# Turning the normalised context earlier in three attention phases of a two-layer transformer kernel

**Trace summary.** One profiled execution on the slowest core, in us unless ns is written; L12 is line 12 of the kernel. 1 busy time (PEld: TensorE's weight loads), 2 busy tenths in 40 slices (PEclk: granted clock), 3 DMA queues, 4 the chain that ended last, 5 costly groups with the idle time before them and its releaser, 6 DMA issues. The chain is left out here.

```text
span 3991.9 us, 98866 instructions
## 1 busy us (share of the span) xinstructions
PE 3305.0 (83%) x32004; PEld 2841.8 (71%) x32005; DVE 2522.3 (63%) x5692; ACT 1700.9 (43%) x3522; POOL 1556.5 (39%) x3040
## 2 busy tenths in 40 slices
PE   5989964599899993788885689888888883779999
PEld 4777753499799992667674477777777773779998
DVE  5777759644344443777774577777777776944444
ACT  3565540133333331555553355555555551023333
POOL 3444426165233325667652334343434334201110
PEclk8999985599999996999998799999999996579999
DMA  5666635354222225788763354555444543423332
GB/s 131 167 161 164 166 107 168 89 111 115 68 76 76 76 70 137 183 189 196 190 167 102 94 130 128 131 128 127 129 124 126 131 127 104 133 79 95 94 94 85
DMA packets 711486, 495.69 MB, mean 124 GB/s; under 512 B 85081, under 2 KB 690137, under 8 KB 711145
## 3 DMA queue, kind: packets, MB, share of 16 engines
q1 hardware_dynamic: 674969, 438.57, 41.8%
q0 software_dynamic: 36176, 52.66, 5.3%
HBM read 192.79 MB, written 93.46 MB: 72 GB/s over the span
## 5 line engine op out<-in xcount | busy, mean ns | idle before, releaser
L1567 DVE TENSOR_TENSOR experts_xT_lo<-experts_PX,experts_xT_hi 128x256 fp32r<-128x256 f32 x264 | 112.1, 425 | 479.5 <-ACT experts_xT_hi L1549 479.5
L523 ACT ACTIVATE mha_probs<-mha_ST 128x512 f32<-128x512 f32 x512 | 303.9, 594 | 255.2 <-PE mha_ST L391 253.4
L1544 ACT ACTIVATE experts_hid<-experts_PH 128x512 f32<-128x512 f32 x264 | 157.9, 598 | 560.3 <-PE experts_PH L1504 560.3
L523 ACT ACTIVATE xattn_probs<-xattn_ST 128x512 f32<-128x512 f32 x512 | 302.9, 592 | 185.5 <-PE xattn_ST L391 185.2
L681 DVE TENSOR_REDUCE xattn_nmax<-xattn_S 128x4 f32<-128x512 f32 x512 | 344.4, 679 | 12.4 <-PE xattn_S L379 12.4
L681 DVE TENSOR_REDUCE mha_nmax<-mha_S 128x4 f32<-128x512 f32 x512 | 340.0, 680 | 5.9 <-PE mha_S L379 5.8
L1528 PE MATMUL experts_PY<-experts_wd_hi,experts_hT_hi 128*128 x1056 | 318.9, 302 | 0.1
L1528 PE MATMUL experts_PY<-experts_wd_lo,experts_hT_hi 128*128 x1056 | 297.5, 282 | 0.0
L1528 PE MATMUL experts_PY<-experts_wd_hi,experts_hT_lo 128*128 x1056 | 297.0, 281 | 0.0
L379 PE MATMUL mha_S<-mha_ks,mha_qs 96*128 96x128 bf16 x2048 | 207.5, 225 | 22.6 <-DMA mha_ks<-mha_k_parts 18.1
L1504 PE MATMUL experts_PH<-experts_wu_hi,experts_xT_hi 128*128 x528 | 211.6, 401 | 5.1 <-DVE experts_xT_lo L1567 5.1
(11 more groups left out here) (300 smaller groups left out, 10411.0 us busy)
## 6 DMA issues: line engine op xcount, KB each, us to landing
xattn_qs<-xattn_q_parts SPq DMA_DIRECT2D x384, 128.0 KB, 2.6
xattn_ks<-xattn_k_parts SPq DMA_DIRECT2D x384, 128.0 KB, 2.5
mha_qs<-mha_q_parts SPq DMA_DIRECT2D x384, 128.0 KB, 2.5
mha_ks<-mha_k_parts SPq DMA_DIRECT2D x384, 128.0 KB, 2.5
expert_rows_scratch<-experts_y_out SPq DMA_DIRECT2D x136, 128.0 KB, 1.9
xattn_ctx_in<-in_ctx SPq DMA_DIRECT2D x32, 512.0 KB, 5.3
x_scratch<-xattn_y_out SPq DMA_DIRECT2D x128, 128.0 KB, 2.6
route_x_in<-x_scratch SPq DMA_DIRECT2D x32, 512.0 KB, 4.6
```

The costliest lines, as they stand in the source:

```text
L523: act.activation(probs[:, i % 2, HB * j:HB * j + HB, :].rearrange("p h q -> p (h q)"), ST[j % 2][:, :], ACT.Exp, scale=float(HD) ** -0.5). ...
L1544: act.activation(hid[:, i % 2, :], PH[i % 2][:, :], ACT.Gelu).then_inc(gelu_done, 1)
L1567: dve.tensor_tensor(xT_lo[:, k, :, :].rearrange("p c t -> p (c t)"), PX[k][:, 0:D], xT_hi[:, k, :, :].rearrange("p c t -> p (c t)"), ALU.s ...
```

**Timings so far.**

- median of 3 runs: 3995.26 us (3986.84 to 3999.74)
- profiled execution: own time / span: 3993.69 us / 3991.9 us
- TensorE busy: 3305.0 us, 83% of the span
- VectorE busy: 2522.3 us, 63%
- ScalarE busy: 1700.9 us, 43%
- GpSimd busy: 1556.5 us, 39%
- mean granted TensorE clock: 0.906
- turned scores (L391) waiting for the DMA of mT: xattn / mha: 3.3 us / 1.0 us
- transposes of o_un (L433) waiting for y_bias (L706): xattn / mha: 28.1 us / 20.0 us

**Reference program.**

```python
q, k, v = query @ Wq.T + bq, key @ Wk.T + bk, value @ Wv.T + bv   # 16 heads of 16
scores = jnp.einsum('bqhd,bkhd->bhqk', q, k) / np.sqrt(HEAD_DIM)
probs = jax.nn.softmax(scores, axis=-1)
out = jnp.einsum('bhqk,bkhd->bqhd', probs, v).reshape(B, -1, EMBED_DIM)
return out @ Wo.T + bo
...
x = x + L0_xattn(layernorm(x), ctx)
x = x + L0_ffn(layernorm(x))        # 8 experts, two a token, and a shared one
x = x + L1_xattn(layernorm(x), ctx)
x = x + L1_ffn(x)                   # two gated attentions, then routed experts
```

**Modification.** In TensorE's program the two transposes of the normalised context leave step 2 and come right behind the transpose of the maximum in step 1, and their wait for the maximum's copy goes. The maximum's transpose writes columns 256 to 319 of X in place of 0 to 63. In ScalarE's program the copy of the maximum waits for the context's transposes as well, and the rounding copy oT_hi follows it in step 1, ahead of the third exp; the copy of the weighed outputs (o_un) is then alone behind the third exp. VectorE's program is unchanged.

```diff
--- before.py
+++ after.py
@@ -407,8 +407,6 @@
 
                     d = i - 2
                     wait(pe, o_tok_done, ub(1, d + 1))
-                    if ub_valid(i + 1):
-                        wait(pe, mT_done, ub(1, i + 2))
                     for c in range(KC):
                         last = pe.transpose(X[:, c * P:(c + 1) * P], o_tok[:, 8 * c:8 * c + 8, :].rearrange("p h d -> p (h d)"), ident[:, :])
                     last.then_inc(oT_ready, 1)
@@ -421,8 +419,6 @@
                             scores(i + 2, j)
                         if ub_valid(i):
                             scores_turned(i, j)
-                        if j == 2 and ub_valid(d) and r not in (1, 2):
-                            turn_normalised(i)
                         if j == 0 and ub_valid(d):
                             wait(pe, o_un_done, ub(1, d + 1))
 
@@ -439,9 +435,8 @@
                             wait(pe, mpart_done, ub(4, i + 2))
                             wait(pe, mT_done, ub(1, i + 1))
                             wait_apart(pe, o_tok_done, ub(1, d + 1), pe_passed)
-                            pe.transpose(X[:, 0:P // 2].bitcast(BF16), mparts[:, (i + 1) % 2, :], identb[:, :]).then_inc(mT_ready, 1)
-                        if j == 2 and ub_valid(d) and r in (1, 2):
-
+                            pe.transpose(X[:, D:D + P // 2].bitcast(BF16), mparts[:, (i + 1) % 2, :], identb[:, :]).then_inc(mT_ready, 1)
+                        if j == 1 and ub_valid(d):
                             turn_normalised(i)
                         if r == 0:
                             if j == 0 and v_late:
@@ -522,19 +517,21 @@
                                 wait(act, pv_done, ub(1, i - 1))
                             act.activation(probs[:, i % 2, HB * j:HB * j + HB, :].rearrange("p h q -> p (h q)"), ST[j % 2][:, :], ACT.Exp,
                                            scale=float(HD) ** -0.5).then_inc(exp_done, 1)
+                        if j == 1 and ub_valid(i + 1):
+                            wait(act, mT_ready, ub(1, i + 2))
+                            if ub_valid(i - 2):
+
+                                wait(act, oT_ready, ub(1, i - 1))
+                            wait(act, negmax_stacked[(i + 1) % 2], 16 * ((i + 1) // 2))
+                            act.activation(mT[:, (i + 1) % 2, :], X[0:PARTS * H, D:D + P // 2].bitcast(BF16), ACT.Copy).then_inc(mT_done, 1)
+                        if j == 1 and ub_valid(i - 2):
+                            wait(act, oT_ready, ub(1, i - 1))
+                            act.activation(oT_hi[:, :, :].rearrange("p c t -> p (c t)"), X[:, 0:D], ACT.Copy).then_inc(oT_hi_done, 1)
                         if j == 2 and ub_valid(i - 1):
                             wait(act, pv_done, ub(1, i))
 
                             wait(act, o_turned, ub(1, i - 1))
                             act.activation(o_un[:, :, :].rearrange("p c t -> p (c t)"), PO[:, :, :].rearrange("p c t -> p (c t)"), ACT.Copy).then_inc(o_un_done, 1)
-                        if j == 2 and ub_valid(i - 2):
-                            wait(act, oT_ready, ub(1, i - 1))
-                            act.activation(oT_hi[:, :, :].rearrange("p c t -> p (c t)"), X[:, 0:D], ACT.Copy).then_inc(oT_hi_done, 1)
-                        if j == 1 and ub_valid(i + 1):
-                            wait(act, mT_ready, ub(1, i + 2))
-
-                            wait(act, negmax_stacked[(i + 1) % 2], 16 * ((i + 1) // 2))
-                            act.activation(mT[:, (i + 1) % 2, :], X[0:PARTS * H, 0:P // 2].bitcast(BF16), ACT.Copy).then_inc(mT_done, 1)
                         if r == 0:
 
                             if U == 1 and j < KC:
```

**Estimate beforehand.** TensorE was taken to set the pace in the attention phases, waiting most for oT_lo where the change acts. 64 us won less some 20 us left about 45 us: 3995 - 45 = 3950 us, range 3915 to 3984 us.

**Outcome.** Faster: a run takes 0.84% less time than it did.

| | before | after |
|---|---|---|
| median of five runs | 3993.54 us (3986.84 to 3999.74) | 3959.74 us (3951.19 to 3965.62) |
| ratio, 95% interval | | 0.9916 (0.9896 to 0.9937) |
| profiled execution, span | 3991.9 us | 3963.3 us |

The kernel became 33.8 us faster. The two profiled spans differ by 28.6 us.

What follows compares the result with a forecast made beforehand.

Steps and rivals of the forecast that it cites:

- which wait pays: Attention phases, output product: the gain is VectorE's idle time ahead of oT_lo (135.3 us), not TensorE's whole 132.3 us wait.
- the won wait: Output product in attention: 121 bodies where TensorE waits for oT_lo, times 0.53 us of VectorE's idle time, 64 us.
- what comes back: Attention phases: some 20 us taken off, for third scores up to 0.2 us later and the next wait, y_bias.
- The strongest way to the other side: Turned scores: later maximum's copy and third exp delay them 0.3 us in 256 bodies, 77 us; 4027 us; slower, chance 0.07.

**Why the prediction was right.**

**The main cause, in two parts.** TensorE's output product needs oT_lo, which VectorE makes from ScalarE's rounding copy of the context, and that copy stood behind the third exp and the copy of the weighed outputs. TensorE's two transposes of the context, for their part, waited for ScalarE's copy of the maximum. Moving the transposes and the rounding copy together did away with both. The weight-load rows of TensorE, whose busy time stayed at 2841.8 us, give one sum. Their wait for oT_lo fell from 158.2 to 116.4 us (on the matmul rows from 132.3 to 91.2), and their idle time ahead of the two transposes from 38.5 to 4.4 us: 41.8 + 34.1 = 75.9 us. Their idle time in all fell by 28.6 us, which is the whole difference of the two traced executions, so 47.3 us came back in other places. The medians differ by 33.8 us.

Neither half does it alone. With only the two copies of ScalarE exchanged the kernel took 3978.85 us, with the rounding copy ahead of the third exp under TensorE's old order 3982.22 us, and with TensorE's new order alone 4037.24 us, against 3991 to 3994 us before and 3959.74 us with both. What TensorE's half is worth depends on where the rounding copy stands: it made the kernel 43.5 us slower with the copy behind both others, changed it by 5.8 us, within the intervals, with the copy between them, and made it 22.5 us faster with the copy ahead of both (these two kernels were measured on different chips; their ratios to the kernel before are 0.9984 and 0.9916).

**Right: which wait pays.** The prediction said that VectorE's idle time ahead of oT_lo (135.3 us) would nearly vanish, and it fell to 15.8 us. It said that the gain is this idle time of VectorE and not TensorE's whole wait, since VectorE must first be done with the third maximum. The trace after the change shows that: of the 91.2 us that TensorE still waits for oT_lo on the matmul rows, 82.1 are in bodies where VectorE came to oT_lo straight from a maximum. In the gated phase TensorE's wait fell from 73.7 to 67.3 us only. The forecast that the maximum's copy would come 0.3 us later also held: it starts 0.54 us behind the start of the maximum's transpose, where it was 0.27 (medians over all bodies).

**Mis-sized: the won wait.** The term was the 121 bodies in which TensorE waited times VectorE's mean idle time of 0.53 us, 64 us. Measured were 41.1 us. The mean was taken over both kinds of phase: in cross attention 68 x 0.62 (79.2 / 128) = 42 us would have been near the measured 34.7 us, but in the gated phase 53 x 0.44 (56.1 / 128) = 23 us stands against 6.4 us. In the trace before, VectorE did not wait for ScalarE at all in 28 of those 53 bodies, and they hold 50.6 of the 73.7 us; it came from a maximum there. In cross attention it did not wait in 6 of 68.

**Mis-sized: what comes back.** The prediction took off 20 us, partly for TensorE's wait for VectorE's y_bias. That wait did not grow (48.1 to 46.6 us). On the matmul rows 43.2 us came back, of which 16.4 us in the turned scores' wait for the maximum's DMA (4.3 to 20.7 us), which the prediction had called off the path. The later copy and the shorter bodies seem to share in it. With the later copy but slower bodies this wait was 9.6 us (TensorE's new order alone, 4037.24 us) and 10.9 us (rounding copy between the other two, 3973.08 us). With the early copy but short bodies (rounding copy ahead of the third exp, TensorE as before, a traced execution of 3966.0 us) it was 8.4 us. How much time an earlier copy would save stays open.

**Missed: a wait that the change takes out.** The prediction said "No work is added or removed on any engine", and counted TensorE's move as a delay of up to 0.2 us and no gain. But the transposes of the kernel before waited for the copy of the maximum, and the change takes this wait out. The description of the change names this wait, but the sum had no term for it. In the trace before, the load for the transposes starts 0.11 us after the end of that copy in 231 of 256 bodies, and where the copy had ended 0.24 us or more earlier (19 bodies) there is no idle time ahead of it. The idle time was 38.5, 37.6 and 38.0 us in the three kernels with TensorE's old order, and 5.6, 5.2 and 4.4 us in the three with the new one. With ScalarE's new order, but the transposes between the third scores and the third turned scores and waiting for the copy, it was 76.2 us and the kernel took 4006.45 us.

So the total came out in part by luck. The mechanism that the prediction named is worth some 15 us when only the two copies of ScalarE are exchanged (14.9 us), and a gain that it had not seen, 34 us of the load's idle time, covered a won wait and a return that were both mis-sized.

**The strongest way to the other side** (a later copy of the maximum and a later third exp delay the turned scores, 4027 us) came about in the whole change only in small, as the 16.4 us more that the turned scores wait. The kernel with TensorE's new order alone took 4037.24 us, near that figure, but for another reason: there the turned scores' wait rose by 5.3 us, while TensorE's wait for oT_lo rose by 59.9 us, as the rounding copy was left behind the third exp and the copy of the outputs, and each product came later (0.22 us in the body looked at).

**What to carry to other kernels.**

Follow a late operand back on the engine that makes it, in that engine's order. If it stands behind an instruction that itself waits for the bottleneck engine, reordering the bottleneck engine moves both, and moving one side alone can lose (43.5 us here) where both together win (33.8 us). Size the gain by the bodies in which the bottleneck waits and the maker of the operand waits too, phase by phase, and not by a mean over phases. Give every wait that a change takes out its own term, however short: 0.15 us in nearly every body was 34 us here. Such a gap can be seen in no matmul row, so read the weight-load rows beside them.

**What the runs showed of the hardware that was not expected.**

In the kernel before, the load of the transposes that waited for the maximum's copy started 0.11 us after the end of that copy, in 231 bodies alike. Where the copy had ended early, the first fp32 transpose came 0.23 us behind the start of four bf16 turned scores (2336.25 to 2336.48), as the next scores do (0.22 us, 289.97 to 290.19 in the body after the change); with the wait it was 0.39 us (297.21 to 297.60). So the change of type between the two groups costs nothing that these rows show. Behind the maximum's single bf16 transpose the fp32 transposes came 0.07 us later (289.45 to 289.52).

The granted clock of the second cross attention was 0.98 of full speed in the traced execution before and 0.95 in the one after, with weight-load busy time 373.12 and 380.66 us for the same loads. Other kernels had 0.95 and 0.97 there with TensorE's old order and 0.97 twice with the new one, so it does not go by the order. Full speed being the 2.4 GHz level, that is a phase at the upper level but for short stretches. The difference of 7.5 us in load time shows that some us of a phase's length can be of this kind; the medians, and not the single traces, carry the verdicts.
